# ScalarE spreads the block scales of a weight quantiser to full width, and two scale products sit on GpSimd

### Which function is being tuned?

```python
def quantize_to_mxfp4(w, block_size=BLOCK_SIZE):      # BLOCK_SIZE = 32, along K
    wb = w.reshape(K // block_size, block_size, N)
    amax = jnp.max(jnp.abs(wb), axis=1, keepdims=True)
    exp = jnp.floor(jnp.log2(jnp.maximum(amax, 1e-30))) - 2.0
    scales = jnp.exp2(exp)
    x = wb / scales
    idx = jnp.digitize(jnp.abs(x), FP4_MIDS)
    q = jnp.sign(x) * FP4_GRID[idx]
    return (q, scales)
...
x = x + _L0_conv_ref(_ln_c(x), ...)      # x * mean of three sigmoid gates
t = t + _L0_ffn_ref(_ln_t(t), ...)       # gelu between two products with the quantised weights
x = x + _L1_conv_ref(_ln_c(x), ...)      # scan along a row, both ways
t = t + _L1_ffn_ref(_ln_t(t), ...)       # mixture of experts
```

### What does the change do?

ScalarE now writes each block's reciprocal to full width into `halves16` and, after the product, each block's scale into `codes`; VectorE's and GpSimd's two products then read dense operands, and the narrow products `scl` and `inv` are gone. `amax` and `pow2` have two slots. The scale products of pieces 0 and 1 are on VectorE, those of pieces 2 and 3 on GpSimd; the first piece of the next quarter is finished before the quarter ends, and the steps on SyncE, TensorE, ScalarE, VectorE and GpSimd are put in another order.

```diff
@@ -109,10 +109,8 @@
     gtmp = small("gtmp", [P, 3], F32)
-    amax = small("amax", [P, NBLK], F32)
-    pow2 = small("pow2", [P, NBLK], F32)
-    scl = small("scl", [P, RING, NBLK], BF16)
-    inv = small("inv", [P, NBLK], BF16)
+    amax = small("amax", [P, RING, NBLK], F32)
+    pow2 = small("pow2", [P, RING, NBLK], F32)
     std = small("std", [TT, NT], F32)
@@ -545,8 +543,8 @@
     raw_loaded = [sem(f"raw_loaded{i}") for i in range(RING)]
-    turned, turned_kept, coded_first, coded, back_turned, weights_kept = (
-        sem("turned"), sem("turned_kept"), sem("coded_first"), sem("coded"), sem("back_turned"), sem("weights_kept"))
+    turned, turned_kept, coded, back_turned, weights_kept = (
+        sem("turned"), sem("turned_kept"), sem("coded"), sem("back_turned"), sem("weights_kept"))
@@ -573,10 +571,7 @@
         i = q * QP + u
-        if u == 0:
-            pe.wait_ge(coded_first, q + 1)
-        else:
-            pe.wait_ge(coded, q * (QP - 1) + u)
+        pe.wait_ge(coded, i + 1)
         pe.wait_ge(weights_kept, i + 1)
@@ -596,40 +591,53 @@
-    QSTEPS = 8
+    QSTEPS = 6
+    quant_step = ["quant_step0", "quant_step1"]
+    inverse_spread, scale_spread = sem("inverse_spread"), sem("scale_spread")
+    def quant_steps(q, u):
+        return q * (QP // RING * QSTEPS) + u // RING * QSTEPS
+    def by_block(t):
+        return t[:].rearrange("p (a b) -> p a b", b=32)
...
+        slot = u % RING
+        one = Steps(dve, quant_step[slot], quant_steps(q, u))
+        dve.wait_ge(turned_kept, q * QP + (u + 1 + RING))
+        one.did(nc.vector.tensor_reduce(amax[:, slot, :], by_block(codes[slot]), AX.X, ALU.max, apply_absolute_value=True))
+        one.wait()
+        one.did(nc.vector.tensor_scalar(amax[:, slot, :], amax[:, slot, :], 1e-30 / CODE_ONE, None, ALU.max))
+        one.wait()
+        one.did(nc.vector.tensor_scalar(pow2[:, slot, :].bitcast(U32), amax[:, slot, :].bitcast(U32), 0x7F800000, None,
+                                        ALU.bitwise_and))
+        one.wait()
+        one.did(nc.vector.reciprocal(amax[:, slot, :], pow2[:, slot, :]))
+    def spread_inverse(act, q, u):
+        slot = u % RING
+        act.wait_ge(sem(quant_step[slot]), quant_steps(q, u) + 4)
+        nc.scalar.activation(by_block(halves16[slot]).bitcast(BF16), view(amax, slot * NBLK, [1, NBLK], [0, 32]), ACT.Copy,
+                             scale=4.0 / CODE_ONE).then_inc(inverse_spread, 1)
+    def quant_halves(dve, q, u):
+        slot = u % RING
+        one = Steps(dve, quant_step[slot], quant_steps(q, u) + 4)
+        dve.wait_ge(inverse_spread, q * QP + (u + 1))
+        one.did(nc.vector.tensor_tensor(halves16[slot][:], codes[slot][:], halves16[slot][:].bitcast(BF16), ALU.mult))
+    def spread_scale(act, q, u):
+        slot = u % RING
+        act.wait_ge(sem(quant_step[slot]), quant_steps(q, u) + 5)
+        nc.scalar.activation(by_block(codes[slot]), view(pow2, slot * NBLK, [1, NBLK], [0, 32]), ACT.Copy,
+                             scale=0.25 * CODE_ONE).then_inc(scale_spread, 1)
+    def quant_codes(dve, q, u):
         i = q * QP + u
-        one = Steps(dve, "quant_step", i * QSTEPS)
-        dve.wait_ge(turned_kept, i + 1 + RING)
-        one.did(nc.vector.tensor_reduce(amax[:], codes[u % RING][:].rearrange("p (a b) -> p a b", b=32), AX.X, ALU.max,
-                                        apply_absolute_value=True))
-    def quant_scales(dve, q, u):
-        i = q * QP + u
-        one = Steps(dve, "quant_step", i * QSTEPS + 1)
-        blocks = codes[u % RING][:].rearrange("p (a b) -> p a b", b=32)
-        one.wait()
-        one.did(nc.vector.tensor_scalar(amax[:], amax[:], 1e-30 / CODE_ONE, None, ALU.max))
-        one.wait()
-        one.did(nc.vector.tensor_scalar(pow2[:].bitcast(U32), amax[:].bitcast(U32), 0x7F800000, None, ALU.bitwise_and))
-        one.wait()
-        one.did(nc.vector.tensor_scalar(scl[:, u % RING, :], pow2[:], 0.25 * CODE_ONE, None, ALU.mult))
-        one.wait()
-        one.did(nc.vector.reciprocal(pow2[:], pow2[:]))
-        one.wait()
-        one.did(nc.vector.tensor_scalar(inv[:], pow2[:], 4.0 / CODE_ONE, None, ALU.mult))
-        one.wait()
-        one.did(nc.vector.tensor_tensor(halves16[u % RING][:].rearrange("p (a b) -> p a b", b=32), blocks,
-                                        view(inv, 0, [1, NBLK], [0, 32]), ALU.mult))
-    def quant_codes(dve, q, u):
-        i = q * QP + u
-        one = Steps(dve, "quant_step", i * QSTEPS + 7)
+        one = Steps(dve, quant_step[u % RING], quant_steps(q, u) + 5)
         y = halves16[u % RING]
@@ -642,10 +650,9 @@
-        blocks, y = [t[u % RING][:].rearrange("p (a b) -> p a b", b=32) for t in (codes, halves16)]
         eng.wait_ge(rounded, q * QP + (u + 1))
-        engine.tensor_tensor(blocks, y, view(scl, u % RING * NBLK, [1, NBLK], [0, 32]), ALU.mult
-                             ).then_inc(coded_first if u == 0 else coded, 1)
+        eng.wait_ge(scale_spread, q * QP + (u + 1))
+        engine.tensor_tensor(codes[u % RING][:], halves16[u % RING][:], codes[u % RING][:], ALU.mult).then_inc(coded, 1)
@@ -712,6 +719,8 @@
             taps(0)
+            piece(2)
+            piece(3)
             taps(1)
@@ -728,8 +737,6 @@
             taps(2)
-            piece(2)
-            piece(3)
             taps(3)
@@ -825,14 +832,14 @@
             ln_spread(pe, n)
-            ln_mean(pe, n + 1)
             turn_back(pe, q, 0)
             turn_piece(pe, q, 2)
+            ln_mean(pe, n + 1)
             channel_means(q, 0)
             turn_max(q, 0)
+            turn_back(pe, q, 1)
             ln_var(pe, n + 1)
             ln_spread(pe, n + 1)
-            turn_back(pe, q, 1)
             turn_piece(pe, q, 3)
@@ -843,16 +850,15 @@
             ln_mean(pe, n + 2)
-            plane_tiles(q, 1, 1)
-            plane_halo(q, 0)
+            plane_tiles(q, 1, 1, 0)
             turn_back(pe, q, 2)
...
                 turn_piece(pe, q + 1, 0)
-            plane_tiles(q, 1, 0)
+            turn_back(pe, q, 3)
+            plane_halo(q, 0)
             plane_halo(q, 1)
...
                 ln_var(pe, nb(0))
-            turn_back(pe, q, 3)
             turn_taps(q, 3)
@@ -902,7 +908,6 @@
             ln_sqtotal(pool_eng, n + 1)
-            quant_scaled(pool_eng, nc.gpsimd, q, 1)
             pool_eng.wait_ge(normed, normed_by(n + 1))
@@ -912,9 +917,8 @@
             quant_scaled(pool_eng, nc.gpsimd, q, 2)
-            if last:
-                quant_scaled(pool_eng, nc.gpsimd, q, 3)
-                ln_sqtotal(pool_eng, n + 2)
+            ln_sqtotal(pool_eng, n + 2)
+            quant_scaled(pool_eng, nc.gpsimd, q, 3)
             pool_eng.wait_ge(hw_gate, n + 2)
@@ -960,23 +962,33 @@
             ln_std(act, n, 1)
-            ln_square(act, n + 1)
             keep_weights(act, q, 0)
             keep_turned(act, q, 2)
+            ln_square(act, n + 1)
+            spread_inverse(act, q, 1)
+            spread_inverse(act, q, 2)
+            spread_scale(act, q, 1)
             ln_std(act, n + 1, 1)
...
             image_gate(q, 1)
+            spread_scale(act, q, 2)
+            spread_inverse(act, q, 3)
+            ln_square(act, n + 2)
+            spread_scale(act, q, 3)
+            if not last:
+                keep_turned(act, q + 1, 0)
+            keep_weights(act, q, 2)
+            keep_weights(act, q, 3)
+            if not last:
+                spread_inverse(act, q + 1, 0)
             plane_act(q, 0)
             if not last:
-                keep_turned(act, q + 1, 0)
-            ln_square(act, n + 2)
+                spread_scale(act, q + 1, 0)
             plane_act(q, 1)
...
                 ln_std(act, nb(0), 0)
-            keep_weights(act, q, 2)
-            keep_weights(act, q, 3)
@@ -984,6 +996,8 @@
         ln_square(act, 0)
+        spread_inverse(act, 0, 0)
+        spread_scale(act, 0, 0)
         quarters(act, quarter)
@@ -1086,17 +1100,16 @@
             ln_rstd(dve, q * 2)
-            quant_codes(dve, q, 0)
             norm_end(q, 0)
...
             norm_start(q, 1)
-            quant_scaled(dve, nc.vector, q, 0)
             quant_largest(dve, q, 1)
-            quant_scales(dve, q, 1)
+            quant_largest(dve, q, 2)
+            quant_halves(dve, q, 1)
             quant_codes(dve, q, 1)
+            quant_scaled(dve, nc.vector, q, 1)
             channel_stats(q, 0)
             ln_rstd(dve, q * 2 + 1)
-            quant_largest(dve, q, 2)
             norm_end(q, 1)
@@ -1105,18 +1118,18 @@
             pool_rows(q, 0)
-            quant_scales(dve, q, 2)
+            quant_halves(dve, q, 2)
             quant_codes(dve, q, 2)
             quant_largest(dve, q, 3)
-            quant_scales(dve, q, 3)
-            quant_codes(dve, q, 3)
             if last:
...
                 norm_start(q + 1, 0)
+            quant_halves(dve, q, 3)
+            quant_codes(dve, q, 3)
             first, second, third = gate_steps(dve, q)
-            first()
             if last:
```

(10 more changed lines are left out.)

### Where does the old version spend its time?

One profiled execution on the slowest core, in us unless ns is written; L12 is line 12 of the kernel. 1 busy time (PEld: TensorE's weight loads), 2 busy tenths in 40 slices (PEclk: granted clock), 3 DMA queues, 4 the chain that ended last, 5 costly groups with the idle time before them and its releaser, 6 DMA issues.

```text
span 1737.0 us, 25180 instructions
## 1 busy us (share of the span) xinstructions
PE 1594.7 (92%) x9050; PEld 1526.3 (88%) x9050; DVE 1213.6 (70%) x1753; ACT 465.7 (27%) x712; POOL 302.8 (17%) x183
## 2 busy tenths in 40 slices
PE   3957758899999999899879999999999999999997
PEld 3755647799999999899869999999999999999997
DVE  6989898588777787699879998544544465554454
ACT  2233122333333334255443434111111111111110
POOL 4545344212222222100022212000000000000000
PEclk9957575899999999899989999999999999999998
DMA  7443230000000000010001000120100014444216
GB/s 176 107 94 113 56 105 23 23 1 1 0 0 0 0 0 25 1 54 20 0 0 38 20 36 20 46 77 24 47 25 24 24 61 62 61 43 67 98 17 58
DMA packets 110791, 71.60 MB, mean 41 GB/s; under 512 B 74212, under 2 KB 102806, under 8 KB 110486
## 3 DMA queue, kind: packets, MB, share of 16 engines
q1 hardware_dynamic: 105943, 70.87, 18.1%
q10 hardware_dynamic: 4800, 0.09, 0.2%
HBM read 56.70 MB, written 16.19 MB: 42 GB/s over the span
## 4 chain that ended last, share of the span: by engine, by line
PE 83%; DVE 10%; issue 3%; ACT 1%; POOL 1%; DMA 0%; SPq 0%; ACTq 0%; DVEq 0%; POOLq 0%
PE bank L1566 42%; PE bank L1203 9%; PE bank L1213 9%; PE bank L1384 7%; PE bank L1657 4%; PE bank L806 3%; PE bank L769 2%; PE bank L278 1%; PE bank L790 1%; PE bank L312 1%; DVE S L346 1%; DVE SQ L338 1%; DVE XN L324 1%; DVE gate L1014 1%; DVE HL L1276 1%
## 5 line engine op out<-in xcount | busy, mean ns | idle before, releaser
L1566 PE MATMUL bank<-xhi,kwh 128*128 (+1 forms) x1024 | 350.0, 342 | 0.3 <-DVEq L2021 0.3
L1566 PE MATMUL bank<-xlo,kwh 128*128 (+1 forms) x1024 | 349.3, 341 | 0.0
L1566 PE MATMUL bank<-xhi,kwl 128*128 (+1 forms) x1024 | 349.0, 341 | 0.0
L1964 DVE TENSOR_TENSOR prod<-sgk,bank 128x392 f32<-128x392 f32 x128 | 71.9, 562 | 271.6 <-ACT sgk L1947 271.6
L1947 ACT ACTIVATE sgk<-bank 128x392 f32<-128x392 f32 x128 | 63.7, 498 | 530.8 <-PE bank L1921 274.6
L1566 PEld LDWEIGHTS bank<-xhi,kwh 128*128 128x128 f32 x1024 | 192.6, 188 | 0.7 <-issue 0.7
L1566 PEld LDWEIGHTS bank<-xlo,kwh 128*128 128x128 f32 x1024 | 192.4, 188 | 0.0
L1566 PEld LDWEIGHTS bank<-xhi,kwl 128*128 128x128 f32 x1024 | 192.2, 188 | 0.0
L1213 PE MATMUL bank<-HH,wq 128*128 128x392 f32 x512 | 183.5, 358 | 0.6 <-DVE HL L1276 0.6
L1203 PE MATMUL bank<-XH,wq 128*128 128x392 f32 x512 | 173.0, 346 | 3.9 <-DVE XH L1024 3.9
L1203 PE MATMUL bank<-XL,wq 128*128 128x392 f32 x512 | 172.6, 345 | 0.9 <-DVE XL L1026 0.8
(11 more groups left out here) (217 smaller groups left out, 3224.8 us busy)
## 6 DMA issues: line engine op xcount, KB each, us to landing
cwraw<-in_L_conv_conv_w SPq DMA_DIRECT2D x16, 576.0 KB, 3.9
kraw<-in_L_ffn_w_gate SPq DMA_DIRECT2D x16, 512.0 KB, 3.6
kraw<-in_L_ffn_w_up SPq DMA_DIRECT2D x16, 512.0 KB, 4.6
y_d<-XC SPq DMA_DIRECT2D x8, 784.0 KB, 3.9
fin<-y_d SPq DMA_DIRECT2D x8, 784.0 KB, 9.4
out<-fin SPq DMA_DIRECT2D x32, 196.0 KB, 8.2
X<-in_x SPq DMA_DIRECT2D x12, 392.0 KB, 6.4
raw<-in_L_ffn_up_kernel SPq DMA_DIRECT2D x8, 512.0 KB, 5.6
```

The costliest lines, as they stand in the source:

```text
L1566: mm = nc.tensor.matmul(dst, w(t), v(t), start=t == 0 and k == 0, stop=t == n - 1 and k == 2)
L1964: nc.vector.tensor_tensor(prod[:, f, :], sgk[:, f, :], banks[2 + f][:, 0:TC], ALU.mult).then_inc(k_prod, 1)
```

### How long did it take before?

| what | value |
|---|---|
| median of 3 runs (lowest, highest) | 1741.02 us (1737.65, 1741.09) |
| the profiled execution | 1738.89 us, its span 1737.0 us |
| granted TensorE clock, mean of the span | 0.936 of full speed |
| third quarter, 187.00 to 263.00 us: busy PE, VectorE, ScalarE, GpSimd | 53.60, 68.94, 19.59, 36.96 us of 76.00 |
| ScalarE's copy of a turned piece to `codes` (line 572) | 1.021 us |
| the narrow product `inv` on VectorE (line 624) | 0.302 us |
| the scale product on VectorE, on GpSimd (line 647) | 1.219 us, 1.899 us |
| the gate stage's end: first weight products of the feed-forward (line 1203) | 323.88 us |

### Did it help?

Change in run time: +0.66%.

The changed kernel took 1750.85 us (median of 4, 1749.73 to 1752.74), the kernel before on the same chip 1740.26 us: ratio 1.0066, interval 1.0053 to 1.0078, slower by 0.66%. The profiled execution took 1752.74 us.

What follows compares the result with a forecast made beforehand. VectorE looked like the gate stage's limit, but order decided at a quarter's close. About 3 us more in each of three quarters, less 1 to 2 us at the start and in the last, gave +7: 1748 us, range 1729 to 1761.

Steps and rivals of the forecast that it cites:

- The gate sum starts about 9 us later: Close of a quarter: with the new order VectorE's gate sum starts near 241.5 us instead of 232.60.
- VectorE's saved work doesn't reach the end: Gate stage: about 5 us of VectorE's work per quarter goes, but order decides at the quarter's close.
- What follows the gate sum: VectorE after the gate sum: 7.5 us of the next piece shrinks to 1.4, next sum near 246.5 instead of 243.33.
- A scale product of 0.6 us more inside the gate: After VectorE's next sum at a quarter's close: a scale product of 0.6 us follows.
- The first half of a quarter gives back 0.5 us: First half of a quarter: it may give back 0.5 us.
- About 3 us more in each of three quarters: Gate stage, net of the quarter's terms: about 3 us more in each of three quarters.
- 1 to 2 us less at the start and in the last quarter: Start and last quarter: 1 to 2 us less.
- The rival: ScalarE's spreads and waits for them cost the time; posed in the follow-up experiments, with no chance given.
- The other way that the prediction named: VectorE's shorter queue and the early load bring the chain forward 5 us a quarter, giving 1727 us; faster had chance 0.27.

### Why was the prediction right, and where it was not?

The prediction was 1748 us, slower, in a range of 1729 to 1761; the kernel took 1750.85 us against 1740.26. The main cause of the loss is the new order of steps at the close of a quarter, where the gate is made: it starts the gate sum on VectorE 6 to 9 us later in each of the first three quarters. With that order alone put back on TensorE, ScalarE and VectorE, the kernel took 1737.9 us, 13 us less. With TensorE's part alone put back it took 1754.18, with ScalarE's and VectorE's alone 1756.42: both must be put back. Below, a quarter runs from VectorE's first reciprocal in it to that of the next, and a time of the third quarter "on the old scale" is shifted so that the quarter's first reciprocal stands at 179.75 us, where the kernel before has it.

- *The gate sum starts about 9 us later, at 241.5 on the old scale instead of 232.60.* Right in the third quarter, from which it was worked out: the sum starts 61.52 us after the quarter's first reciprocal against 52.85, which is 241.3 on the old scale. The chain is the one that was counted (two turns, the copy, the reduction, the spread, the gate): the tiles end at 242.98 us, the gate sum starts at 249.40, 6.4 us later where about 7 were forecast. In the first two quarters the gate sum came only 6.5 and 6.0 us later (60.49 us after the first reciprocal against 53.95, and 60.05 against 54.02).
- *VectorE's saved work doesn't reach the end.* Right in this order. VectorE's busy time in the third quarter fell from 68.85 to 61.92 us, by 6.9 where about 5 were forecast, while the quarter grew from 76.04 to 80.42. The product that makes the halves went from 1.226 us to 0.69 where nothing else stretched it. The Trainium skill (VectorE: DVE Perf Modes, "Mode 2×_1P") says that a two-tensor operation on 16-bit operands with unit step handles two elements a cycle; the trace agrees, with a ratio of 1.8.
- *What follows the gate sum, 7.5 us of the next piece's work, shrinks to 1.4 us.* Wrong in size. From the end of the sum (252.67) to the next one (257.47) it took 4.8 us: the three rounding steps took 1.84, 1.94 and 1.11 us beside GpSimd's work, where they take 0.43 us each otherwise. The next sum came at 249.3 on the old scale and not 246.5 (the forecast's own terms add up to 246.2).
- *A scale product of 0.6 us more inside the gate.* Right in the term, wrong in the effect. The product took 0.68 us, but the end of the quarter, from the second sum on, got shorter, from 12.46 to 10.83 us: GpSimd's sums were over by then (busy 0.00 us), and the gated product and the update took 3.41 and 3.42 us instead of 4.94 and 4.02.
- *The first half of a quarter gives back 0.5 us.* It gave back 0.9 in the third quarter: 19.97 us against 20.88 to the second normalisation.
- *About 3 us more in each of three quarters.* Near in the sum: 2.2, 1.5 and 4.4 us, 8.1 together where 9 were forecast. This is luck in part, as misses cancelled: the gate sum was less late than forecast in two quarters, the next piece's work behind it took 3.4 us more, and the end of the quarter was 1.6 us shorter instead of 0.6 longer.
- *1 to 2 us less at the start and in the last quarter.* This is the step that failed. The start cost 4.4 us and the last quarter 0.3. Two things hold up the start, and each is enough alone. The first square root on ScalarE ran at 29.23 us instead of 24.81, as the first piece's two spreads stand ahead of it in ScalarE's list and wait for VectorE; and the rounding and scale product of the first piece now stand ahead of the first reciprocal in VectorE's list. Moving VectorE's first reciprocal ahead of the first piece's finish changed nothing (1752.89 us): it then waited 5.03 us for that square root. With the spreads gone but the new order kept, the square root was over at 25.01 us and the reciprocal still came at 29.31. No run undid both.

The rival, that the spreads on ScalarE and the waits for them cost the time, holds at the start alone, where the order costs as much. With the new arithmetic (the spreads and the dense products) in the old order the kernel took 1739.61 us, no different from the 1741.05 us of the kernel before beside it, while with the new order and the old arithmetic it took 1762.26 us.

The other way that the prediction named, the whole chain brought forward by 5 us a quarter to 1727 us, did not come about. Even in the old order at the close, where VectorE's saved work does shorten the kernel, the four quarters were 5.2 us shorter together, and 4.2 us of that went at the start.

### What carries over to other kernels?

Work taken off the busiest engine pays only if the steps that this engine waits for still come as early: here VectorE had 24.4 us less to do and the kernel took 10.6 us longer. When lists are reordered to make room, follow the chain to its next long step on every engine before counting the work saved. A hand-over that spans three in-order lists is as late as the latest of them, so a reordering may have to be undone on more than one of them before anything comes back. Two delays of the same step hide each other in the same way, as at the start here. A helper step placed on an idle engine is better put behind that engine's urgent step than ahead of it; the delayed first square root suggests this, but no run here moved the step.

### What did the runs show that I had not expected?

The same three rounding steps of VectorE on 128 x 1024 16-bit elements took 0.43 us each alone and up to 1.94 us beside GpSimd's sums. In the third quarter each long one ended 0.28 to 0.29 us after a GpSimd instruction had ended (254.43 after 254.15, 256.41 after 256.12, 257.55 after 257.27), which looks as if it had waited for that instruction; no run moved GpSimd's work alone to show it. GpSimd's first sum over the input took 2.01 us beside them, where in the kernel before it took 4.60 us beside VectorE's second sum and gated product. Who runs beside whom moves several us between the engines without any change in their work.

The worth of one saving depended on the order around it. The spreads in place of the narrow products gave at most 2.8 us in the old order (ratio 0.9993, lower bound 0.9984, of 1741.05 us), as the first reciprocal, 4.1 us later, took back most of the 5.0 us that the quarters won. But in the new order the kernel with them is about 11 us faster than without (1750.85 against 1762.26 us).

A table load on ScalarE took 1.28 us, and the next instruction began 1.29 us after the load's start (25.60 to 26.89 us). The Trainium skill (ScalarE: Activation LUTs, "What ACT_TABLE_LOAD costs") gives about 1283 ns for the load, which agrees, and some 1380 ns of drain besides, which this trace doesn't show; here the measurement decides.
